# A graph layer with a fused residual and layer norm: the closing drain dropped, the bias added by VectorE, more rows fetched by the sync engine

## The chip, the cores and the metric

The kernel runs on one core of one Trainium2 chip. The time is the device time of one execution in microseconds, as the median of several runs.

## The reference

`x` is 100000 x 256 in float32; `src` and `dst` are the ends of 25000 edges, sorted by `dst`. The graph layer inside takes its number of edges and nodes from the data.

```python
ones    = 1 per edge
out_deg = max(segment_sum(ones, src), 1);  in_cnt = segment_sum(ones, dst)
t1      = x @ W1
msg     = (t1[src] + (x[src] * x[dst]) @ W2) / (sqrt(out_deg[src]) * sqrt(out_deg[dst]))
agg     = segment_sum(msg, dst)
embed   = where(in_cnt > 0, t1 + agg, 0) + b
embed   = leaky_relu(embed, 0.01)
embed   = embed / max(norm(embed), 1e-12)
out     = layernorm(x + embed)
```

A node without incoming edges gets the same constant vector for `embed`, whatever its row: leaky(b) over its norm. Only nodes with edges need gathers and matrix products.

## The kernel before, in words

The work has two parts. The **dense part** goes over all rows of `x` in 98 chunks of 1024 rows (the last has 672): load, add the constant vector, statistics, layer norm, store. VectorE adds (L761) and takes statistics (L818), ScalarE normalises (L532) and issues the store (L548), the sync engine issues the load (L321) three chunks ahead. The **pair part** handles the edges. They lie in 197 tiles of 127 edges, two tiles to a pair, 99 pairs. Its results are scattered over the rows that the dense part wrote, so no scatter may start before the last dense store has landed.

The order of the work is written out in one list, which each engine runs through: dense steps, and among them, one in five from the 34th on, the first twelve pair steps (`pairs_in` is 12); the other pairs follow behind the dense part. A pair step q holds pieces of several pairs, so that the pairs overlap:

- SyncE: loads the keys of pair q + 3 into one of three buffers once pair q's have been compared (`load_keys`, L327), and then fetches rows of sources (`fetch_rows`).
- VectorE: clamp of the norms of pair q - 6 (L873), compare of the keys for pair q + 1 (`match_keys`, L847), leaky relu of pair q - 5 in PSUM (L900), `combine(q - 2)` (L858, L859), the residual of pair q - 6 (L919), statistics of pair q - 7 (L929).
- ScalarE: copy of pair q - 4's products from PSUM (`copy_emb`, L604), then the carried row between two tiles (`carry`, L591), squares (L614), the other carried row, the transposed rows (L597), the normalised rows of pair q - 9 (L633), which releases the scatter, and the norms (L621).
- TensorE: the carried row of the first tile (`carried`, L966), the sums of pair q - 1 (`sums`, L977), transposes (L990), the carried row of the second tile, and `products(q - 3)`: one matmul that puts the bias in PSUM as three bfloat16 parts (L999) and eight float32 products on it (L1005).
- GpSimd: all indirect transfers. Before the scatters it gathers destinations and sources of the first pairs and looks up the degrees of all edges (`look_up`, L470; 394 transfers), with the sources of pairs 20 to 29 among them. Then, pair by pair: scatter of pair p (L481), sources of pair p + 28 (L451), destinations of pair p + 32 (L462), while there are any.

The sources of a few tiles don't come by GpSimd's gather. They are named in `BY_ROW`, the even tiles of six pairs (29, 42, 55, 68, 81, 94). For them the sync engine reads the row numbers into its registers, `GROUP` at a time (L387), and issues one transfer of one row for each edge (L392), `PER_PAIR` of them in a pair step, beginning 17 pairs ahead of the pair that needs them. The first row of such a tile is the carried one and isn't fetched; the first register load of a tile is therefore one shorter than the others and starts one element into the tile.

The program is one block. At its end each engine drains and all meet at semaphores (L122).

Of the kernel before, what the change touches and what calls it, by code (L numbers as in the profile page):

```python
# [19 lines left out]
def gnn_resnorm(nc, x, src, dst, w1, w2, b, out):  # L20
# [6 lines left out]
    ALU = mybir.AluOpType  # L27
# [65 lines left out]

    BY_ROW = [2 * p for p in range(29, 98, 13)]
    PER_PAIR, GROUP = 10, 16

    def batch(k):
        return range(HT * k, min(HT * (k + 1), USED))  # L100
# [21 lines left out]
    with ctx:  # L122
# [6 lines left out]
        def sem(name):  # L129
            return ctx.enter_context(nc.semaphore(name))  # L130
# [4 lines left out]
        ident = sb("ident", [P, P])  # L135
        w_sb = sb("w_sb", [P, 2, KB, D])
        eps = sb("eps", [P, 1])
        ones3 = sb("ones3", [3, P], BF16)
        bias3 = sb("bias3", [3, 2, D], BF16)

# [31 lines left out]

        with ExitStack() as shared:
            iota_i = sb("iota_i", [P, LO + HC], I32, stack=shared)
            bb = sb("bb", [P, D], stack=shared)
            csq = sb("csq", [P, D], stack=shared)
            cst = sb("cst", [P, D], stack=shared)
            cn = sb("cn", [P, 4], stack=shared)
            split_f = sb("split_f", [1, 2, D], stack=shared)
            split_h = sb("split_h", [1, 3, D], BF16, stack=shared)  # L180
            rows_i = sb("rows_i", [P, 3, 2, P], I32, stack=shared)
            rows_f = sb("rows_f", [P, 3, 2, P], stack=shared)
            rows_k = sb("rows_k", [P, 2, P], stack=shared)
            cols_i = sb("cols_i", [P, 2, TILES], I32, stack=shared)
            hilo_i = sb("hilo_i", [P, 2, 2, TILES], I32, stack=shared)
            same = sb("same", [P, TILES], stack=shared)
# [83 lines left out]
        s_sums = sem("s_sums")  # L270
        s_ab = sem("s_ab")
        s_emb = sem("s_emb")
        s_z = sem("s_z")
        s_leaky = sem("s_leaky")
        s_sq = sem("s_sq")
# [9 lines left out]
        s_done = sem("s_done")  # L285
        s_scat = sems("s_scat", 4)

        block = ctx.enter_context(nc.Block())

        def parts(c):  # L290
            return (PL, RL) if c == CHUNKS else (P, R)
# [23 lines left out]
        def _(sp):  # L315
# [25 lines left out]
                sp.dma_start(rows_i[:, k, 0, :], shifted_rows(k, 1, TOP, P)).then_inc(s_rows, 16)  # L341
            for k in range(3):
                sp.dma_start(rows_i[0:FULL, k, 1, :], shifted_rows(k, TOP + 1, FULL, P)).then_inc(s_rows, 16)
            sp.dma_start(bb[:, :], b.rearrange("(o d) -> o d", o=1).to_broadcast([P, D])).then_inc(s_bias, 16)
            sp.wait_ge(s_pads, 3)
            for k, (vec, on) in enumerate(vecs):
                last = USED - 1 - (TOP + 1)
# [47 lines left out]
            def dense_step(c):  # L395
                if is_chunk(c + AHEAD):
                    load(c + AHEAD)

            def pair_step(q):
                if is_pair(q + NK):  # L400
# [119 lines left out]
        def _(act):  # L520
# [77 lines left out]
                                     ACT.Copy).then_inc(s_xdt, 1)  # L598

            def copy_emb(q):  # L600
                act.wait_ge(s_emb, q + 1)
                if q >= NZ:
                    act.wait_ge(s_leaky, q - NZ + 1)
                nc.scalar.activation(z[:, q % NZ, :, :].rearrange("p h d -> p (h d)"), ps_e[q][:, :],  # L604
                                     ACT.Copy).then_inc(s_z, 1)
# [66 lines left out]
        def _(dve):  # L672
# [7 lines left out]
            for k, pad in enumerate((PAD_SRC, PAD_DST, PAD_DST + 1)):  # L680
                nc.vector.memset(rows_i[FULL:P, k, 1, :], pad).then_inc(s_pads, 1)
            nc.vector.memset(look[:, USED:TILES, :], 1.0)
            dve.wait_ge(s_bias, 16)
            setup(nc.vector.tensor_copy(split_h[:, 0, :], bb[0:1, :]))
            nc.vector.scalar_tensor_tensor(out=cst[:, :], in0=bb[:, :], scalar=SLOPE, in1=bb[:, :],
                                           op0=ALU.mult, op1=ALU.max).then_inc(s_leakyb, 1)
            setup(nc.vector.tensor_tensor(split_f[:, 0, :], bb[0:1, :], split_h[:, 0, :], ALU.subtract))
            setup(nc.vector.tensor_copy(split_h[:, 1, :], split_f[:, 0, :]))
            setup(nc.vector.tensor_tensor(split_f[:, 1, :], split_f[:, 0, :], split_h[:, 1, :], ALU.subtract))
            nc.vector.tensor_copy(split_h[:, 2, :], split_f[:, 1, :]).then_inc(s_split, 1)  # L690
# [171 lines left out]
            def pair_step(q):  # L862
                need = {(2 * p + 1) // LT for p in (q + 3,) if is_pair(p)} if q > 0 else {0, 1}
                need = [g for g in sorted(need) if g not in weighed]
                weighed.update(need)
                for g in need:
                    edge_weights(g)
                if is_pair(q - 6):
                    m = q - 6
                    dve.wait_ge(s_norm, m + 1)  # L870
                    if m >= NS:
                        dve.wait_ge(s_unit, m - NS + 1)
                    nc.vector.tensor_scalar(nrc[:, m % NS, :], nrm[:, m % NS, :], 1e-12, None, ALU.max).then_inc(s_clamp, 1)  # L873
                if is_pair(q - 9):
                    m = q - 9
                    dve.wait_ge(s_esd, m + 1)
                    if m >= NS:
                        dve.wait_ge(s_done, m - NS + 1)
                    nc.vector.reciprocal(ers[:, m % NS, :], esd[:, m % NS, :]).then_inc(s_ers, 1)
                for g in need:  # L880
                    edge_weights_end(g)
                if q == 0:
                    match_keys(0)
                if is_pair(q + 1):
                    match_keys(q + 1)
                if is_pair(q - 6):
                    m = q - 6
                    dve.wait_ge(s_clamp, m + 1)
                    if m >= NS:
                        dve.wait_ge(s_y, m - NS + 1)  # L890
                    nc.vector.reciprocal(unit[:, m % NS, :], nrc[:, m % NS, :]).then_inc(s_unit, 1)
                if is_pair(q - 9):
                    m = q - 9
                    dve.wait_ge(s_ers, m + 1)
                    nc.vector.scalar_tensor_tensor(out=enm[:, m % NS, :], in0=emv[:, m % NS, :, 0], scalar=-1.0,
                                                   in1=ers[:, m % NS, :], op0=ALU.mult, op1=ALU.mult).then_inc(s_enm, 1)
                if is_pair(q - 5):
                    m = q - 5
                    dve.wait_ge(s_z, m + 1)
                    nc.vector.scalar_tensor_tensor(out=ps_e[m][:, :], in0=ps_e[m][:, :], scalar=SLOPE,  # L900
                                                   in1=z[:, m % NZ, :, :].rearrange("p h d -> p (h d)"), op0=ALU.mult,
                                                   op1=ALU.max).then_inc(s_leaky, 1)
                if is_pair(q - 2):
                    combine(q - 2)
                if is_pair(q - 8):
                    m = q - 8
                    dve.wait_ge(s_est, m + 1)
                    if m >= NS:
                        dve.wait_ge(s_enm, m - NS + 1)
                        dve.wait_ge(s_esd, m - NS + 1)  # L910
                    for h in range(2):
                        last = nc.vector.bn_aggr(emv[:, m % NS, h, :], est[:, m % NS, h, :])
                    last.then_inc(s_evar, 1)
                if is_pair(q - 6):
                    m = q - 6
                    dve.wait_ge(s_unit, m + 1)
                    for h in range(2):
                        t = (2 * m + h) % KD
                        last = nc.vector.scalar_tensor_tensor(out=xd[:, t, :], in0=ps_e[m][:, h * D:(h + 1) * D],  # L919
                                                              scalar=unit[:, m % NS, h:h + 1], in1=xd[:, t, :],  # L920
                                                              op0=ALU.mult, op1=ALU.add)
                    last.then_inc(s_y, 1)
                if is_pair(q - 7):
                    m = q - 7
                    dve.wait_ge(s_y, m + 1)
                    if m >= NS:
                        dve.wait_ge(s_evar, m - NS + 1)
                    for h in range(2):
                        last = nc.vector.bn_stats(est[:, m % NS, h, :], xd[:, (2 * m + h) % KD, :])  # L929
                    last.then_inc(s_est, 1)  # L930
# [12 lines left out]
        def _(pe):  # L943
# [49 lines left out]
            def products(q):  # L993
                pe.wait_ge(s_ab, q + 1)
                if ring[q] in ring[:q]:
                    pe.wait_ge(s_y, max(k for k in range(q) if ring[k] == ring[q]) + 1)
                if q == first_on_cst:
                    pe.wait_ge(s_added, STEPS)
                nc.tensor.matmul(ps_e[q][:, :], ones3[:, :], bias3[:, :, :].rearrange("p h d -> p (h d)"),  # L999
                                 start=True, stop=False)  # L1000
                for h in range(2):
                    acc = ps_e[q][:, h * D:(h + 1) * D]
                    for m in range(2):
                        for k in range(KB):
                            last = nc.tensor.matmul(acc, ab[:, q % NA, m, h, k, :], w_sb[:, m, k, :],  # L1005
                                                    start=False, stop=(h == 1 and m == 1 and k == KB - 1))
                last.then_inc(s_emb, 1)

            def pair_step(q):
# [44 lines left out]
```

## Time and profile before

| | us |
|---|---|
| median of 3 runs | 1261.62 (1261.3 to 1262.21) |
| the profiled execution | 1261.68 |
| its span, first to last instruction | 1259.9 |
| busy: TensorE, VectorE, ScalarE, GpSimd | 753.8, 1030.9, 867.4, 948.3 |

The dense part ends at about 647 us of the span; behind it only pairs are worked on. L-numbers are lines of the kernel. Starts and lengths in the rows below are microseconds of the span. A bracket behind a row of the timeline is the idle time of its engine ahead of it and what ended it; "issue" there is time in which the engine waited for nothing that the profile shows. SPq, ACTq and POOLq are the queues (sequencers) of the sync engine, ScalarE and GpSimd. "x8" merges instructions of the same kind.

### The profile page before, as it was taken

The numbers are of one execution on the slowest core, as the hardware profiler recorded it, in microseconds if no ns is written. First come the engines' busy times: TensorE is split into PE (matmuls) and PEld (weight loads), VectorE is DVE, ScalarE is ACT, GpSimd is POOL, SyncE is SP. The second block draws the span as 40 slices with busy tenths as digits, with TensorE's granted clock in tenths as the row PEclk, the third lists the DMA queues.
The fourth block names the chain that finished last, engine by engine and source line by source line (L and its number), as shares of the span: only waits on it lengthen the run. The fifth ranks groups of instructions, "written<-read, shape, count | busy, mean of one in ns | idle before, by whom it ended". The sixth has DMA issues, their size and how long they took to land.

```text
span 1259.9 us, 18711 instructions
## 1 busy us (share of the span) xinstructions
PE 753.8 (60%) x3665; PEld 510.2 (40%) x3665; DVE 1030.9 (82%) x3336; ACT 867.4 (69%) x2192; POOL 948.3 (75%) x989
## 2 busy tenths in 40 slices
PE   3775000011132223333149999999999999999990
PEld 1442000000011112222126676766676766767670
DVE  6998999999999999999966766666666667666672
ACT  4797888878878887888876555565555665555653
POOL 6777777777777777777777777777777777777775
PEclk9998555565566666666669999999999999999996
DMA  8577999999999999999942333433344444444321
GB/s 292 174 278 244 344 416 414 404 391 377 396 387 369 390 360 357 359 367 345 355 156 86 106 109 115 118 116 121 116 121 119 123 121 123 119 121 120 115 94 69
DMA packets 88977, 293.15 MB, mean 233 GB/s; under 512 B 29946, under 2 KB 45600, under 8 KB 64030
## 3 DMA queue, kind: packets, MB, share of 16 engines
q1 hardware_dynamic: 33806, 117.34, 26.3%
q10 hardware_dynamic: 14368, 102.81, 19.8%
q0 software_dynamic: 40688, 71.81, 19.0%
q14 instruction: 85, 0.70, 0.2%
q8 instruction: 30, 0.49, 0.2%
HBM read 168.28 MB, written 128.82 MB: 236 GB/s over the span
## 4 chain that ended last, share of the span: by engine, by line
PE 42%; DVE 41%; DMA 5%; ACT 5%; issue 3%; POOL 2%; ACTq 0%; SPq 0%; POOLq 0%; DVEq 0%
PE ps L1005 23%; DVE xy L761 15%; DVE bst L818 15%; PE ps L977 7%; PE ps L966 7%; DMA out_dram<-xd,six 3%; ACT xy L532 3%; PE ps L990 3%; DVE oh_lo L739 2%; PE ps L999 2%; POOL out_dram L481 2%; PE ps L957 1%; DVE var L808 1%; DVE oh_hi L737 1%; DMA out_dram<-xy 1%
## 5 line engine op out<-in xcount | busy, mean ns | idle before, releaser
L470 POOL DMA_INDIRECT look<-degree_root_table,tix x394 | 372.5, 945 | 120.0 <-issue 119.4
L532 ACT ACTIVATE xy<-xy,nmr,rstd 128x256 f32<-128x256 f32 (+1 forms) x783 | 404.2, 587 | 35.0 <-DVE nmr L782 25.3
L1005 PE MATMUL ps<-w_sb,ab 128*128 128x256 f32 x1584 | 386.8, 399 | 0.0
L966 PE MATMUL ps<-xs,match 128*1 128x256 f32 x394 | 123.4, 396 | 424.4 <-ACT xs L591 270.9
L1005 PEld LDWEIGHTS ps<-w_sb,ab 128*128 128x128 f32 x1584 | 306.1, 198 | 65.6 <-issue 24.6
L818 DVE BATCH_NORM_STATS2 bst<-xy 128x6 f32<-128x256 f32 (+1 forms) x783 | 282.8, 402 | 0.0
L481 POOL DMA_INDIRECT out_dram<-xd,six x197 | 197.7, 1003 | 60.1 <-issue 53.4
L451 POOL DMA_INDIRECT xs<-in_x_dram,rix x191 | 188.2, 985 | 59.4 <-issue 56.1
L761 DVE TENSOR_TENSOR xy<-xy,ps 128x2048 f32<-128x2048 f32 x98 | 222.5, 2271 | 0.3 <-DMA xy<-in_x_dram 0.3
L462 POOL DMA_INDIRECT xd<-in_x_dram,rix x182 | 173.7, 955 | 55.5 <-issue 55.5
L966 PEld LDWEIGHTS ps<-xs,match 128*1 128x1 f32 x394 | 17.3, 80 | 476.4 <-issue 476.2
L604 ACT ACTIVATE z<-ps 128x512 f32<-128x512 f32 x99 | 59.2, 598 | 188.6 <-PE ps L1005 184.5
L873 DVE TENSOR_SCALAR nrc<-nrm 128x2 f32<-128x2 f32 x99 | 20.5, 207 | 140.6 <-ACT nrm L621 140.6
L977 PE MATMUL ps<-match,xs 128*128 128x128 f32 x792 | 116.4, 291 | 0.0
L977 PEld LDWEIGHTS ps<-match,xs 128*128 128x128 f32 x792 | 97.5, 194 | 43.7 <-issue 43.7
L591 ACT ACTIVATE xs<-ps 1x256 f32<-1x256 f32 x197 | 73.1, 371 | 57.4 <-PE ps L966 55.9
L858 DVE TENSOR_TENSOR ab<-ps,xdt 128x512 f32<-128x512 f32 x99 | 68.3, 690 | 49.7 <-PE ps L1005 49.5
L633 ACT ACTIVATE xd<-xd,enm,ers 128x256 f32<-128x256 f32 x198 | 106.3, 584 | 0.0
L957 PE MATMUL ps<-oh_hi,oh_lo 128*128 128x392 f16 x394 | 74.0, 350 | 30.6 <-ACT oh_hi L559 16.6
L919 DVE SCALAR_TENSOR_TENSOR xd<-ps,unit,xd 128x256 f32<-128x256 f32 x198 | 83.5, 462 | 0.0
L614 ACT ACTIVATE sq<-ps 128x256 f32<-128x256 f32 x198 | 73.7, 372 | 6.9 <-DVE ps L900 3.7
L929 DVE BATCH_NORM_STATS2 est<-xd 128x6 f32<-128x256 f32 x198 | 73.3, 411 | 0.0
(84 smaller groups left out, 911.3 us busy)
## 6 DMA issues: line engine op xcount, KB each, us to landing
xy<-in_x_dram SPq DMA_DIRECT2D x97, 1024.0 KB, 8.8
out_dram<-xy ACTq DMA_DIRECT2D x97, 1024.0 KB, 8.4
kr<-edge_keys SPq DMA_DIRECT2D x99, 128.0 KB
xs<-in_x_dram SPq DMA_DIRECT2D x762, 1.0 KB
look<-degree_root_table,tix POOLq DMA_INDIRECT x394, 6.3
out_dram<-xd,six POOLq DMA_INDIRECT x197, 2.5
xs<-in_x_dram,rix POOLq DMA_INDIRECT x191, 3.0
xd<-in_x_dram,rix POOLq DMA_INDIRECT x182, 3.6
```

The source lines that it names most:

```text
L451: nc.gpsimd.indirect_dma_start(xs[:, t % KX, :], None, x, bass.IndirectOffsetOnAxis(ap=rix[:, t, 0:1], axis=0)).then_inc(s_xsin[t % 8], 16)
L462: nc.gpsimd.indirect_dma_start(xd[:, t % KD, :], None, x, bass.IndirectOffsetOnAxis(ap=rix[:, t, 1:2], axis=0)).then_inc(s_xdin[t % 8], 16)
L470: nc.gpsimd.indirect_dma_start(look[:, t, k:k + 1], None, table, bass.IndirectOffsetOnAxis(ap=tix[:, t, k:k + 1], axis=0)).then_inc(s_look ...
L481: nc.gpsimd.indirect_dma_start(out, bass.IndirectOffsetOnAxis(ap=six[:, t, 0:1], axis=0), xd[:, t % KD, :], None, bounds_check=last_row, o ...
L532: ins = nc.scalar.activation(xy[0:pc, slot, r, :], xy[0:pc, slot, r, :], ACT.Identity, scale=rstd[0:pc, slot, r:r + 1], bias=nmr[0:pc, slo ...
L633: ins = nc.scalar.activation(xd[:, t, :], xd[:, t, :], ACT.Identity, scale=ers[:, q % NS, h:h + 1], bias=enm[:, q % NS, h:h + 1])
L761: nc.vector.tensor_tensor(rows, rows, ps_cst[0:pc, :, :].to_broadcast([pc, rc, D]), ALU.add).then_inc(s_added, 1)
L818: ins = nc.vector.bn_stats(bst[0:pc, c % 2, r, :], xy[0:pc, slot, r, :])
L957: ins = nc.tensor.matmul(hist[m][:, 0:HC], oh_lo[:, k % HB, t % HT, m * P:(m + 1) * P], oh_hi[:, k % HB, t % HT, :], start=t == 0, stop=t ...
L966: nc.tensor.matmul(ps_c, match[:, t // 2 % NM, t % 2, 0:1], xs[:, t % KX, :], start=True, stop=True).then_inc(s_csum, 1)
L977: last = nc.tensor.matmul(ps_s[q % 2][:, at:at + P], xs[:, t % KX, k * P:(k + 1) * P], match[:, q % NM, h, :], start=True, stop=True)
L1005: last = nc.tensor.matmul(acc, ab[:, q % NA, m, h, k, :], w_sb[:, m, k, :], start=False, stop=(h == 1 and m == 1 and k == KB - 1))
```

## The change

Three edits. The block is opened so that GpSimd doesn't drain at its end. For the pairs behind the dense part (12 to 98) TensorE no longer puts the bias in PSUM; VectorE adds it there, from a broadcast tile in SBUF that now lives through the whole kernel, ahead of `combine`, and ScalarE's copy waits for that. `BY_ROW` names eight tiles (of pairs 22, 30, 40, 50, 60, 70, 80, 90), the registers are loaded 32 at a time, 13 rows are fetched in a pair step, and in the dense steps that have no chunk left to load the sync engine fetches 10 rows of the first such tile.

```diff
-    BY_ROW = [2 * p for p in range(29, 98, 13)]
-    PER_PAIR, GROUP = 10, 16
+    BY_ROW = [2 * p for p in (22, 30, 40, 50, 60, 70, 80, 90)]
+    PER_DENSE, PER_PAIR, GROUP = 10, 13, 32
...
+        bb = sb("bb", [P, 1, D])
...
-            bb = sb("bb", [P, D], stack=shared)
...
-        block = ctx.enter_context(nc.Block())
+        block = ctx.enter_context(nc.Block(no_gpsimd_drain=True))
...
             def dense_step(c):
                 if is_chunk(c + AHEAD):
                     load(c + AHEAD)
+                else:
+                    fetch_rows(PER_DENSE, BY_ROW[0:1])
...
             def copy_emb(q):
-                act.wait_ge(s_emb, q + 1)
+                if q < pairs_in:
+                    act.wait_ge(s_emb, q + 1)
+                else:
+                    act.wait_ge(s_biased, q - pairs_in + 1)
...
+                if is_pair(q - 4) and q - 4 >= pairs_in:
+                    m = q - 4
+                    dve.wait_ge(s_emb, m + 1)
+                    both = ps_e[m][:, :].rearrange("p (h d) -> p h d", h=2)
+                    nc.vector.tensor_tensor(both, both, bb[:, :, :].to_broadcast([P, 2, D]), ALU.add).then_inc(s_biased, 1)
                 if is_pair(q - 2):
                     combine(q - 2)
...
-                nc.tensor.matmul(ps_e[q][:, :], ones3[:, :], bias3[:, :, :].rearrange("p h d -> p (h d)"),
-                                 start=True, stop=False)
+                if q < pairs_in:
+                    nc.tensor.matmul(ps_e[q][:, :], ones3[:, :], bias3[:, :, :].rearrange("p h d -> p (h d)"),
+                                     start=True, stop=False)
...
                             last = nc.tensor.matmul(acc, ab[:, q % NA, m, h, k, :], w_sb[:, m, k, :],
-                                                    start=False, stop=(h == 1 and m == 1 and k == KB - 1))
+                                                    start=(q >= pairs_in and m == 0 and k == 0),
+                                                    stop=(m == 1 and k == KB - 1 and (h == 1 or q >= pairs_in)))
```

## Rows read from the trace of the kernel before

**Rows 1.** Page, DMA issues: transfers, median us from issue to landing.

```profile
xs<-in_x_dram,rix POOLq DMA_INDIRECT x191, 3.0
```

**Rows 2.** Waits of GpSimd: waiting line, releaser, total us, times, longest.

```profile
POOL look L470 <- issue: 119.4, 392, 0.3
...
POOL out_dram L481 <- ACT xd L633: 1.5, 5, 0.3
```

**Rows 3.** Timeline of GpSimd at 692 to 695 us: start, length.

```profile
691.90 0.99 POOL L451 DMA_INDIRECT xs<-in_x_dram,rix  x1 [0.30 <-issue]
...
694.48 0.95 POOL L462 DMA_INDIRECT xd<-in_x_dram,rix  x1 [0.30 <-issue]
```

**Rows 4.** Timeline at the end, ScalarE's last blocks and GpSimd's scatters.

```profile
1235.36 1.08 ACT L633 ACTIVATE xd<-xd,enm,ers 128x256 f32<-128x256 f32 x2
...
1238.61 0.98 POOL L481 DMA_INDIRECT out_dram<-xd,six  x1 [0.30 <-issue]
...
1240.70 2.06 ACT L633 ACTIVATE xd<-xd,enm,ers 128x256 f32<-128x256 f32 x4
...
1248.92 0.98 POOL L481 DMA_INDIRECT out_dram<-xd,six  x1 [0.30 <-issue]
```

**Rows 5.** Line 122 behind 1240 us: ns min/median/max, first and last start.

```profile
L122 POOLq DRAIN  x1: 8071/8071/8071, 1251.6 to 1251.6; - x1
...
L122 POOLq EVENT_SEMAPHORE  x2: 17/17/17, 1259.7 to 1259.8; - x2
```

**Rows 6.** Chain of waits within one pair: start, us, what.

```profile
1155.62 3.65 PE ps L1005 x16
...
1161.84 0.32 PE ps L999
1162.16 3.65 PE ps L1005 x16
```

**Rows 7.** Timeline of one pair at 1159 to 1164 us.

```profile
1159.31 0.60 ACT L604 ACTIVATE z<-ps 128x512 f32<-128x512 f32 x1 [2.04 <-PE ps L1005]
1159.40 0.69 DVE L858 TENSOR_TENSOR ab<-ps,xdt 128x512 f32<-128x512 f32 x1 [0.52 <-PE ps L1005]
...
1159.83 0.37 ACT L591 ACTIVATE xs<-ps 1x256 f32<-1x256 f32 x1
...
1161.25 0.59 PE L966 MATMUL ps<-xs,match 128*1 128x256 f32 x2
...
1163.84 0.17 DVE L873 TENSOR_SCALAR nrc<-nrm 128x2 f32<-128x2 f32 x1 [1.57 <-ACT nrm L621]
```

**Rows 8.** The sync engine: its register loads (ns min/median/max), and its timeline.

```profile
L387 SPq TENSOR_LOAD <-source_rows x48: 1883/2052/7602, 620.8 to 1140.1; - x48
...
L387 SPq TENSOR_LOAD <-source_rows x1: 6111/6111/6111, 727.1 to 727.1; - x1
...
642.80 0.37 SPq L327 DMA_DIRECT2D kr<-edge_keys  x1
...
1102.65 0.35 SPq L327 DMA_DIRECT2D kr<-edge_keys  x1
1103.20 3.92 SPq L392 DMA_DIRECT2D xs<-in_x_dram  x10
1107.16 0.35 SPq L327 DMA_DIRECT2D kr<-edge_keys  x1
...
1125.45 0.35 SPq L327 DMA_DIRECT2D kr<-edge_keys  x1
```

**Rows 9.** Timeline around the dense stage: sync engine's loads, last store, first scatter.

```profile
409.58 0.49 SPq L327 DMA_DIRECT2D kr<-edge_keys  x1
414.20 24.20 SPq L321 DMA_DIRECT2D xy<-in_x_dram  x5
...
646.94 0.34 ACTq L548 DMA_DIRECT2D out_dram<-xy  x1
...
660.99 1.02 POOL L481 DMA_INDIRECT out_dram<-xd,six  x1 [0.30 <-issue]
```

More of the change, by code:

```diff
@@ L272, in gnn_resnorm @@
         s_emb = sem("s_emb")
+        s_biased = sem("s_biased")
         s_z = sem("s_z")
@@ L343, in _ @@
                 sp.dma_start(rows_i[0:FULL, k, 1, :], shifted_rows(k, TOP + 1, FULL, P)).then_inc(s_rows, 16)
-            sp.dma_start(bb[:, :], b.rearrange("(o d) -> o d", o=1).to_broadcast([P, D])).then_inc(s_bias, 16)
+            sp.dma_start(bb[:, 0, :], b.rearrange("(o d) -> o d", o=1).to_broadcast([P, D])).then_inc(s_bias, 16)
             sp.wait_ge(s_pads, 3)
@@ L683, in _ @@
             dve.wait_ge(s_bias, 16)
-            setup(nc.vector.tensor_copy(split_h[:, 0, :], bb[0:1, :]))
-            nc.vector.scalar_tensor_tensor(out=cst[:, :], in0=bb[:, :], scalar=SLOPE, in1=bb[:, :],
+            setup(nc.vector.tensor_copy(split_h[:, 0, :], bb[0:1, 0, :]))
+            nc.vector.scalar_tensor_tensor(out=cst[:, :], in0=bb[:, 0, :], scalar=SLOPE, in1=bb[:, 0, :],
                                            op0=ALU.mult, op1=ALU.max).then_inc(s_leakyb, 1)
-            setup(nc.vector.tensor_tensor(split_f[:, 0, :], bb[0:1, :], split_h[:, 0, :], ALU.subtract))
+            setup(nc.vector.tensor_tensor(split_f[:, 0, :], bb[0:1, 0, :], split_h[:, 0, :], ALU.subtract))
             setup(nc.vector.tensor_copy(split_h[:, 1, :], split_f[:, 0, :]))
```

## The prediction

> **What bounds the kernel now.** I read the list of waits first, for GpSimd alone. The reader is to see that nearly all its idle time is put down to "issue", 0.30 us between two instructions, and that even the waits named after another engine are 0.3 us, the same gap [rows 2]. So GpSimd goes from one indirect transfer to the next without ever being held; and the pair of gathers from 691.90 to 694.48 costs 2.58 [rows 3]. The end of the timeline says how it finishes: the last scatter starts at 1248.92, though ScalarE had its row block ready at 1242.76 (1240.70 + 2.06) [rows 4]. GpSimd's own list of work sets the time up to about 1251.4.
>
> Behind it runs TensorE, which takes 6.54 us a pair without a gap (1155.62 to 1162.16; carried row, sums, transposes, bias, products; the bias is 0.32 us of it, the products 3.65 [rows 6]). It is close behind GpSimd: the block of pair 94 is ready at 1236.44 and scattered from 1238.61, 2.17 us later, the smallest such distance of the last ten pairs (pair 98 has 6.2) [rows 4]. So a gain of GpSimd beyond 2.17 us needs TensorE's chain to be earlier too.
>
> The last view is the one line that closes the block: on GpSimd a DRAIN starts at 1251.6 and takes 8071 ns, and the closing semaphores of all engines come behind it, at 1259.7 [rows 5]. No transfer and no compute instruction runs in these 8 us.
>
> **The drain.** It goes, and the closing semaphores can follow at 1251.6. That is 8.07 us. Below nothing it can't cost. The other end is nothing saved: if what the drain waits for has to be waited for by something behind the profiled span, the 1.78 us between the span of 1259.9 and the execution's 1261.68 would grow to 9.85. The last scatter had landed when the drain began (GpSimd waits for it, and had passed that wait), so I see nothing of the kernel's that could be left; I take the full 8.07.
>
> **The sources.** The list of tiles that the sync engine fetches grows from six to eight, so GpSimd issues two gathers fewer: 2.58 us [rows 3]. Before the scatters both versions leave out one (pair 29 before, pair 22 after; gathers up to pair 29 stand there), so both savings fall behind 660.99, where the scatters start [rows 9]. GpSimd's end would be 2.58 earlier.
>
> **The bias.** For 87 of 99 pairs TensorE loses 0.32 us: 6.22 a pair, and its chain 87 x 0.32 = 27.8 us shorter if nothing else holds it. VectorE gets 87 additions of 512 columns in PSUM, each like the addition of the same size that takes 0.69 us [rows 7]. They sit between the products and the copy of the result: products end at 1159.27, VectorE's next instruction starts 0.13 later (1159.40), the copy would then start at 1160.12 instead of 1159.31, and the carried row, which stands 0.52 behind the copy on ScalarE (1159.31 to 1159.83) and takes 0.37, would be ready at about 1161.0. TensorE wants it at 1161.25 [rows 7]. 0.2 us are left, so this path hides. VectorE itself idles 1.57 us a pair ahead of the clamp of the norms and 0.52 ahead of the combine [rows 7], 2.1 together; the addition and the shorter pair take 0.69 + 0.32 = 1.0 of them. The norms follow ScalarE, at most 0.8 later than now (1160.12 - 1159.31), so VectorE comes to its next addition just about when the products end. I take 6.22 us a pair, and 6.22 + 0.69 = 6.91 as the other bound, if the addition stood wholly in the loop: 0.37 over today.
>
> **The sync engine.** This is the step that costs. A step without a register load and with ten rows takes 4.51 us (1102.65 to 1107.16), of which 0.55 stand before the first row, so a row is 0.40 [rows 8]. A tile of 127 rows now takes ten steps: 10 x 0.55 + 127 x 0.40 = 56.3 us. To it come its register loads: now one of 15 registers (6.11 us in the row shown; the others that open a tile are alike) and seven of 16 (median of all 48 loads 2.05) [rows 8]; after the change one of 31 and three of 32. The trace has neither size. Below, each costs what the nearest one costs: 6.1 + 3 x 2.05 = 12.3. Above, in proportion to registers: 12.6 + 3 x 4.1 = 24.9. The rows say that the number of registers isn't what is paid for (15 cost three times as much as 16), so I take the lower end, 68.6 us a tile, 6.86 a step. That is more than TensorE's 6.22 and even than today's 6.54: over the pairs 13 to 82, in which the sync engine fetches without a pause, it becomes the slowest of the three.
>
> It is still not what ends last. The keys that it fetches in step q are for pair q + 3, so it may fall almost three pairs behind. Step 13 starts at 642.80 [rows 8]; seven tiles later, at 642.8 + 7 x 68.6 = 1123.0, it issues the keys of pair 86, which are compared some 3 us later (an estimate from the 3.0 us that a gather takes to land [rows 1]): 1126.0. Today that point is at 1125.45 (counted by steps of 6.54 from one keys' transfer to the next) [rows 8], so TensorE's chain is then 0.6 late. By pair 94 the missing bias gives back 8 x 0.32 = 2.6, so it is 2.0 us early there, the distance to GpSimd is 2.17 + 2.0 = 4.2, and GpSimd's 2.58 is covered with 1.6 to spare. From there every further microsecond that a tile's loads cost is 7 us of the chain.
>
> The Trainium skill has a rule against this change: Runtime: NRT & Kernel Launch, section Instruction fetch mechanics, puts a register load at about 200 ns a register, in bulk too. By it a tile's loads would be 6.2 + 3 x 6.4 = 25.4 us, like the upper end. The trace doesn't bear it out: it would give 3.2 for 16 registers where 2.05 stand, and 3.0 for 15 where 6.11 stand.
>
> **The dense stage.** Tile 44 is fetched there, 13 rows in each of the pair steps 5 to 11. The sync engine pauses 4.6 us between the keys at 409.58 and the next load at 414.20 [rows 9]; 13 rows and a load of 31 need some 5.2 + 6.1 = 11.3, so a chunk's load leaves up to 7 us late, about what it has in hand. I count 0 for it and 4 us as the bound. It would be hidden: the last store is issued at 646.94 and GpSimd comes to the wait for the stores at about 660.7 [rows 9], TensorE's start has the margin named.
>
> **The sum** for the profiled execution: 1261.68 - 8.07 - 2.58 = 1251.0 (span 1249.2). It stands 0.06 above the median of 1261.62, which I neglect.
>
> **Rivals.** (1) The sync engine's register loads cost more than today's, and it sets the pace of the pairs. For: the size isn't in the trace, 15 registers already take 6.1, and the margin is 1.6 us over seven tiles. Against: 15 against 16. Break-even with before is where the loads of a tile cost (2.58 + 8.07 + 1.6) / 7 = 1.75 us over my 12.3. With each 32 as two loads of 16 and 31 as 15 and 16 it is 20.5, that is 7 x 8.2 - 1.6 = 56 us: 1307, slower. At the upper end 7 x 12.6 - 1.6 = 87: 1338. A load of 31 that costs one more step of 1.5 us gives 7 x 1.5 - 1.6 = 9: 1260. (2) The drain's time comes back behind the span: 1261.68 - 2.58 = 1259.1. For: nobody sees what it waits for. Against: at its start all transfers have landed. (3) The additions stand in the loop of the pairs. For: the 0.2 us that ScalarE's carried row has left. Against: VectorE's 2.1 us. At 6.91 the chain would be 82 x 0.37 = 30 us late at pair 94, so the end at 1261.68 - 8.07 - 2.17 + 30 = 1281, slower; it decides from 6.54 a pair, and 6.66 is the break-even (10.2 us over 82 pairs). (4) Chunk loads late in the dense stage shift the sync engine's step 13: 4 us cost 4 - 1.6 = 2.4, which gives 1253.4.
>
> **Chances.** The forecast, 1249.5 to 1252.5, 0.55. Rival 1 0.21, of which 0.04 faster, 0.02 no change and 0.15 slower. Rival 2 0.10 (it lies at the edge of what can be told: 0.08 faster, 0.02 no change). Rival 3 0.05, of which 0.02 faster and 0.03 slower. Rival 4 0.09, faster. Faster by over 0.2% (2.5 us, about what a measurement of this kernel can tell) is then 0.78, within it 0.04, slower 0.18. The range goes from 1249.5 to 1270, which leaves out the dear part of rivals 1 and 3 (0.15) and little below.
>
> **What would show it.** Right: a span near 1249.2 with 1.8 us around it; GpSimd's waits still all 0.3 us; no DRAIN of microseconds; 189 gathers of sources; TensorE's pair at 6.8 to 6.9 with idle time between 670 and 1120 and at 6.2 to 6.3 behind it; register loads of about 6.1 and 2.05 us. Wrong: loads of 32 at 2.6 or more; GpSimd waiting for ScalarE's blocks at the scatters for microseconds; waits of the compare for keys long before pair 40; or a total that exceeds the span by some 10 us.

## The result, and the profile after

The changed kernel takes 1359.17 us (median of 4, 1356.5 to 1363.0), the kernel before beside it 1261.46. The ratio is 1.0778, with an interval of 1.0759 to 1.0797: 98 us slower, where 10.6 us faster had been forecast, and far outside the range.

The page of the changed kernel, its span, the granted clock of TensorE in 40 slices and GpSimd's gathers of sources:

```profile
span 1356.9 us, 19373 instructions
PEclk9997555555666666666799788998989989899997
xs<-in_x_dram,rix POOLq DMA_INDIRECT x189, 2.9
```

There are 189 gathers where [rows 1] has 191, and the execution's 1358.68 stands 1.8 us over the span, as before. From the 21st slice on, where only pairs are left, the granted clock is below 0.9 in eight of 20 slices. TensorE is kept waiting there: between 700 and 1200 us it is busy for 411 of the 500 us, where the kernel before has it busy for all 500, at a clock of 1.00.

The end, GpSimd's last scatter from the timeline and its entries at the line that closes the block (ns min/median/max, first and last start):

```profile
1354.03 0.98 POOL L484 DMA_INDIRECT out_dram<-xd,six  x1 [0.30 <-issue]
...
L122 POOLq EVENT_SEMAPHORE  x2: 17/17/17, 1356.7 to 1356.8; - x2
...
L122 POOLq COMPARE_BRANCH  x1: 38/38/38, 1356.5 to 1356.5; - x1
```

There is no DRAIN between the branch and the semaphores, 0.2 us apart, where [rows 5] has 8.07.

The waits (who waited for whom: total us, times, longest):

```profile
POOL out_dram L484 <- ACT xd L639: 113.0, 35, 7.0
...
DVE match L853 <- DMA kr<-edge_keys: 99.7, 29, 11.8
...
DVE xy L767 <- DMA xy<-in_x_dram: 11.0, 2, 9.2
```

GpSimd, which waited for no block before [rows 2], now waits 113 us for them. VectorE waits 99.7 us for the keys that the sync engine loads, a wait that the kernel before doesn't have at all. And in the dense stage VectorE waits for chunks. The keys and the chunks come from the sync engine, and the blocks come late if the keys do; so all three point to it.

Its register loads, all 32, then one of 31 registers, one of 32, and the first one in the dense stage:

```profile
L388 SPq TENSOR_LOAD <-source_rows x32: 3602/3856/16139, 412.3 to 1213.4; - x32
...
L388 SPq TENSOR_LOAD <-source_rows x1: 13649/13649/13649, 738.7 to 738.7; - x1
...
L388 SPq TENSOR_LOAD <-source_rows x1: 3844/3844/3844, 766.2 to 766.2; - x1
...
L388 SPq TENSOR_LOAD <-source_rows x1: 16139/16139/16139, 412.3 to 412.3; - x1
```

A load of 31 takes 13.6 us and one of 32 takes 3.8, against 6.1 for 15 and 2.05 for 16 in [rows 8]. The sync engine's timeline, around a tile's first step and at the first step behind the last tile:

```profile
654.39 1.45 SPq L328 DMA_DIRECT2D kr<-edge_keys  x2
...
738.21 0.35 SPq L328 DMA_DIRECT2D kr<-edge_keys  x1
752.49 4.77 SPq L393 DMA_DIRECT2D xs<-in_x_dram  x12
757.31 0.36 SPq L328 DMA_DIRECT2D kr<-edge_keys  x1
...
1168.19 0.35 SPq L328 DMA_DIRECT2D kr<-edge_keys  x1
1168.73 5.14 SPq L393 DMA_DIRECT2D xs<-in_x_dram  x13
1173.92 0.35 SPq L328 DMA_DIRECT2D kr<-edge_keys  x1
1174.46 9.23 SPq L393 DMA_DIRECT2D xs<-in_x_dram  x13
1183.74 0.35 SPq L328 DMA_DIRECT2D kr<-edge_keys  x1
...
1231.37 17.62 SPq L328 DMA_DIRECT2D kr<-edge_keys  x6
```

Step 23 begins at 738.21 and step 83 at 1231.37: (1231.37 - 738.21) / 6 = 82.2 us for ten steps, without a pause. A step of 13 rows takes 5.73 us without a register load (1168.19 to 1173.92) and 9.82 with one of 32 (1173.92 to 1183.74), so such a load adds 4.1 us to its step, 0.3 more than its own 3.8. Step 13 is the second transfer of the first row, at 655.5 (654.39 + 1.45 - 0.35), against 642.80 in [rows 8].

### The profile page after: what moved, and what is told of

Its sections match the earlier page's. It is cut to its first block, busy times and chain, and to the rows that moved or that the text cites. A ratio compares the mean times of both kernels' runs of the same rounds, so it can differ in the third digit from the quotient of the medians.

```text
span 1356.9 us, 19373 instructions
## 1 busy us (share of the span) xinstructions
PE 759.1 (56%) x3578; PEld 523.8 (39%) x3578; DVE 1080.5 (80%) x3423; ACT 857.2 (63%) x2192; POOL 945.6 (70%) x987
## 3 DMA queue, kind: packets, MB, share of 16 engines
q1 hardware_dynamic: 34314, 117.60, 24.8%
## 4 chain that ended last, share of the span: by engine, by line
DVE 38%; SPq 32%; issue 17%; POOL 4%; ACT 4%; DMA 2%; PE 2%; ACTq 0%; POOLq 0%; DVEq 0%
SPq L393 18%; DVE xy L767 14%; DVE bst L824 14%; SPq L388 12%; POOL out_dram L484 4%; ACT xy L535 3%; DVE oh_lo L745 3%; SPq L328 2%; DVE oh_hi L743 1%; DMA xy<-in_x_dram 1%; DMA out_dram<-xy 1%; DVE var L814 1%; PE ps L1018 1%; PE ps L968 1%; DVE rstd L833 1%
## 5 line engine op out<-in xcount | busy, mean ns | idle before, releaser
L977 PE MATMUL ps<-xs,match 128*1 128x256 f32 x394 | 126.8, 406 | 523.5 <-ACT xs L594 368.1
L1018 PE MATMUL ps<-w_sb,ab 128*128 128x256 f32 x1584 | 413.1, 420 | 0.0
L1018 PEld LDWEIGHTS ps<-w_sb,ab 128*128 128x128 f32 x1584 | 325.4, 211 | 93.1 <-issue 27.1
L853 DVE TENSOR_SCALAR match<-kr,cols,weight 128x128 f32<-128x128 f32 x198 | 61.0, 362 | 105.6 <-DMA kr<-edge_keys 99.7
L913 DVE TENSOR_TENSOR ps<-ps,bb 128x512 f32<-128x512 f32 x87 | 60.4, 694 | 28.7 <-PE ps L1018 25.4
L594 ACT ACTIVATE xs<-ps 1x256 f32<-1x256 f32 x197 | 71.3, 362 | 7.1 <-PE ps L977 4.7
```

What stands on the lines that cost most here:

```text
L977: nc.tensor.matmul(ps_c, match[:, t // 2 % NM, t % 2, 0:1], xs[:, t % KX, :], start=True, stop=True).then_inc(s_csum, 1)
```

## The experiments

**Which loads are dear.** The kernel before with eleven register loads of various starts and sizes where the sync engine has nothing left to do.

```diff
+            probes = ((0, 16), (1, 15), (0, 15), (1, 16), (0, 32), (1, 31), (0, 8), (0, 4), (0, 1), (4, 16), (2, 16))
+            for k, (at, size) in enumerate(probes):
+                _, values = nc.values_load_multi_w_load_instructions(
+                    src_rows[100 * P + at:100 * P + at + size] ...)
+                sp.dma_start(probed[0:1, k:k + 1], x[bass.ds(values[-1], 1), 0:1]).then_inc(s_probed, 16)
```

A first version had no transfer behind the loads:

> The kernel before with eleven register loads added on the sync engine behind its last work (it idles some 65 us there); they go into registers that nothing reads. Start element in a tile and number of registers: (0,16) (1,15) (0,15) (1,16) (0,32) (1,31) (0,8) (0,4) (0,1) (4,16) (2,16). Theory A (the start decides: a load from an element that is not at a multiple of some block is read register by register, 0.4 us each; an aligned one in blocks): (0,16) 2.0, (0,32) 3.8, (1,15) 6.2, (1,31) 13, but (0,15) about 2 to 2.4 and (1,16) about 6.6; (4,16) near 2, (2,16) near 6.6 or in between. Theory B (the number decides: 16 and 32 are read in blocks, 15 and 31 singly): (0,15) 6.2, (1,16) 2.0. Theory C (a load is cut into pieces of a power of two): (0,8), (0,4), (0,1) each cost about what one piece costs, (0,15) the four pieces of it, 6.2. The kernel's time stays at 1261.5 in all three.

Its registers had no reader, the loads are missing from the trace, and it told nothing but a time of 1260.9. The second version:

> The kernel before with eleven register loads added on the sync engine behind its last work, each followed by a 4-byte transfer from a row that its last register names, so that the loads are issued (those of the kernel without such a use were not). Start element in a tile and number of registers: (0,16) (1,15) (0,15) (1,16) (0,32) (1,31) (0,8) (0,4) (0,1) (4,16) (2,16). Theory A (the start decides: a load that doesn't start at a block is read register by register, 0.4 us each): (0,16) 2.0, (0,32) 3.8, (1,15) 6.2, (1,31) 13, (0,15) 2 to 2.4, (1,16) 6.6. Theory B (the number decides): (0,15) 6.2 and (1,16) 2.0. Theory C (pieces of a power of two, each the same): (0,8), (0,4), (0,1) cost alike and (0,15) four times as much. (4,16) and (2,16) tell the size of the block in A. The time stays at 1261.5.

The loads in its trace, in the order of the list:

```profile
L429 SPq TENSOR_LOAD <-source_rows x1: 1876/1876/1876, 1182.4 to 1182.4; - x1
L429 SPq TENSOR_LOAD <-source_rows x1: 6055/6055/6055, 1184.8 to 1184.8; - x1
L429 SPq TENSOR_LOAD <-source_rows x1: 2794/2794/2794, 1191.4 to 1191.4; - x1
L429 SPq TENSOR_LOAD <-source_rows x1: 6438/6438/6438, 1194.6 to 1194.6; - x1
L429 SPq TENSOR_LOAD <-source_rows x2: 3667/5052/6438, 1194.6 to 1201.5; - x2
L429 SPq TENSOR_LOAD <-source_rows x1: 12539/12539/12539, 1205.7 to 1205.7; - x1
L429 SPq TENSOR_LOAD <-source_rows x1: 1220/1220/1220, 1218.7 to 1218.7; - x1
L429 SPq TENSOR_LOAD <-source_rows x1: 702/702/702, 1220.4 to 1220.4; - x1
L429 SPq TENSOR_LOAD <-source_rows x1: 679/679/679, 1221.5 to 1221.5; - x1
L429 SPq TENSOR_LOAD <-source_rows x1: 1932/1932/1932, 1222.7 to 1222.7; - x1
L429 SPq TENSOR_LOAD <-source_rows x1: 6473/6473/6473, 1225.1 to 1225.1; - x1
```

The row marked x2 holds two loads, the one of the row above it (6438 ns) and the fifth of the list: (0, 32) takes 3667 ns. The start decides, so theory A holds: 16 registers cost 1.88 us from element 0 and 1.93 from element 4, but 6.44 from element 1 and 6.47 from element 2. One register and four from element 0 cost the same (0.68, 0.70), eight 1.22.

A sum that I fitted to these rows is 0.3 us + 0.39 us for each read, where a read is four registers if the load starts at a multiple of four, and one register otherwise: (0, 15) has three reads of four and three of one, 0.3 + 6 x 0.39 = 2.6 against 2.79; (1, 31) has 31, 12.4 against 12.54. It meets ten rows within 0.15 us and gives 3.4 for (0, 32), 0.25 too little. The "reads" are my reading of the sums; the trace shows a load as a whole. Theory B falls by (0, 15) and (1, 16), theory C by (0, 8) against (0, 4). The time of this kernel, one run, was 1264.0 against 1261.2; I don't read that difference.

**The parts alone.** The drain alone left out of the kernel before:

> The kernel before with the drain alone left out. Theory (the drain is pure waiting at the end): 8.1 us less, 1253.4. Rival (what it waits for is waited for behind the span): 1261.5, with some 10 us between span and time.

Measured 1252.82 against 1261.58, ratio 0.9929 (0.9915 to 0.9942). The span ends with GpSimd's semaphores 0.2 us behind its branch, and the profiled time stands 1.8 us over the span: nothing comes back behind it. Drain and additions together, rows as before:

```diff
-    BY_ROW = [2 * p for p in (22, 30, 40, 50, 60, 70, 80, 90)]
-    PER_DENSE, PER_PAIR, GROUP = 10, 13, 32
+    BY_ROW = [2 * p for p in range(29, 98, 13)]
+    PER_PAIR, GROUP = 10, 16
```

> The changed kernel with the fetched rows as before (six tiles, ten rows a step, 16 registers a load): drain out and additions on VectorE are left. Theory (the sync engine is the whole loss): like the drain alone, 1253.4, since GpSimd issues the same transfers; TensorE's chain ends some 20 us earlier, at 6.2 to 6.3 us a pair, so GpSimd's distance to it grows from 2.2. Rival (the additions stand in the loop of the pairs): pairs of over 6.54 us, up to 6.91, and 1265 to 1281.

Measured 1253.41, ratio 0.9934 (0.9921 to 0.9948), the same as the drain alone. Its trace shows TensorE's pair, and the last blocks against the last scatter:

```profile
1127.26 0.59 PE L975 MATMUL ps<-xs,match 128*1 128x256 f32 x2
...
1133.48 0.59 PE L975 MATMUL ps<-xs,match 128*1 128x256 f32 x2
...
1215.91 2.06 ACT L637 ACTIVATE xd<-xd,enm,ers 128x256 f32<-128x256 f32 x4
...
1247.81 0.98 POOL L482 DMA_INDIRECT out_dram<-xd,six  x1 [0.30 <-issue]
```

6.22 us a pair, and the last block is ready 29.8 us ahead of its scatter, where it was 6.2 in [rows 4]. The additions are hidden, and TensorE's chain gains 23.6 us of distance of the 27.8 that 87 missing matmuls of 0.32 promise.

The rows alone, with drain and bias matmul as before:

> The kernel before with the eight tiles, 13 rows a step and loads of 32 alone; drain and bias matmul as before. Theory (the sync engine's 82.3 us a tile set the pace): the change's 1359.2 plus the drain's 8.1 and some 16 pairs x 0.32 = 5 at the end, 1372. Rival (the additions share in the loss): clearly less, by their part.

Measured 1363.22, ratio 1.0806 (1.0789 to 1.0822): the whole loss, though 9 us under the 1372 of my sum. The sum had 5 us for the bias at the end, which don't show: from step 83 to the end of the span it is 1359.9 - 1226.2 = 133.7 us, the 125.5 of the changed kernel and the drain. The other 4 lie ahead of that, as step 83 begins 5.1 us earlier than in the changed kernel; the runs don't show why. The changed kernel with the bias matmul instead of the additions:

> The changed kernel with the bias matmul for all pairs as before and no additions: the rows and the drain of the change alone. Theory (the sync engine sets the pace and the additions lie beside it): 1359, and not less than 1355. Rival (the additions stand in the loop of the pairs): less by their 87 x 0.69 = 60, or a good part of it.

Measured 1360.55, ratio 1.0765 (1.0749 to 1.0782), beside 1.0778: no difference. The additions have no part in the loss.

**The loads of the changed kernel.** Aligned: the first load of a tile begins at the carried row's number.

```diff
-                            src_rows[t * P + e:t * P + e + size] ...
-                        rows.extend(values)
+                            src_rows[t * P + first:t * P + first + GROUP] ...
+                        rows.extend(values[e - first:])
```

> The changed kernel with the first load of a tile begun at the tile's first element, the carried row's number among its 32 registers and unused; nothing else. A tile's loads would be 4 x 3.8 = 15.2 instead of 24.7 us and a tile 71.3 + instead of 82.3. Theory (the sync engine's time per tile sets the pace): keys of pair 86 at 643 + 7 x 71.3 = 1142 instead of 1231, 17 us late against before, seen in the end as 15: 1253 + 15 = 1268. Rival (something else of the fetch, the 1016 transfers or their contention, slows the pairs): well above 1290.

Measured 1286.26, ratio 1.0197 (1.0168 to 1.0226). 73 of the 98 us are gone with one edit of an address. The 18 us above my 1268 are in the trace: step 83 begins at 1158.6 instead of 1142, because step 13 begins at 648.9 (6 later) and a tile takes 72.8, not 71.3: each load adds 4.1 us to its step, and I had counted 3.8. With loads of 16 in place of 32:

> The changed kernel with loads of 16 registers instead of 32, still eight tiles and 13 rows a step. A tile's loads would be 6.3 + 7 x 2.05 = 20.6 and a tile 76.7 us. Theory (the time per tile sets the pace, all of it by its loads): 7 x 5.6 = 39 us less than the changed kernel, and some 5 less of lateness from the dense stage: 1315. Rival (larger loads are as cheap as smaller ones per row, the rows are the cost): 1359.

Measured 1327.35 (two runs), ratio 1.0521 (1.05 to 1.0542), 32 us less than the changed kernel. Its first load of a tile has 15 registers from element 1 and takes 6.2 us instead of 13.4, and the rest of the tile costs a little more. I had expected 44 less. The trace has step 83 at 1201.1: a tile takes 78.3 us, not 76.7, as eight loads add more to their steps than their own time, and step 13 is 2.6 us earlier, not 5. The direction and most of the size follow from the loads.

**The tile in the dense stage.** Seven tiles, without that of pair 22:

```diff
-    BY_ROW = [2 * p for p in (22, 30, 40, 50, 60, 70, 80, 90)]
+    BY_ROW = [2 * p for p in (30, 40, 50, 60, 70, 80, 90)]
...
-                else:
-                    fetch_rows(PER_DENSE, BY_ROW[0:1])
```

> The changed kernel without the tile of pair 22, so the sync engine fetches nothing in the dense stage; seven tiles, loads of 31 and 32 as in the changed kernel. In it step 13 of the sync engine began at 655.5 and step 83 at 1231.4. Theory (start of step 13 plus seven times 82.3 us, and 125.4 from there to the end): step 13 at 642.8 again, step 83 at 1219, 12.7 less: 1346.5. Rival (the tile in the dense stage costs nothing, the start is late for another reason): 1359.

Measured 1346.72, ratio 1.0659 (1.0642 to 1.0675), as forecast, though step 13 begins 2.1 us later than I had expected. Its timeline of the sync engine:

```profile
644.89 0.33 SPq L328 DMA_DIRECT2D kr<-edge_keys  x1
...
1219.40 6.59 SPq L328 DMA_DIRECT2D kr<-edge_keys  x4
```

From step 83 to the end it is 1346.4 - 1219.4 = 127.0 us; in the changed kernel 125.5, in the aligned one 1284.0 - 1158.6 = 125.4. The span is the sync engine's step 83 plus about the same time (125.2 to 127.0), in all kernels without the drain that it bounds. What made the late start is in the changed kernel's own trace: the dense stage's first load of registers kept the sync engine from 412.3 to 428.4, and VectorE stood for its chunk:

```profile
439.58 2.29 DVE L767 TENSOR_TENSOR xy<-xy,ps 128x2048 f32<-128x2048 f32 x1 [9.20 <-DMA xy<-in_x_dram]
...
657.84 0.34 ACTq L551 DMA_DIRECT2D out_dram<-xy  x1
```

The last store of the dense part, the second row, is issued at 657.84, 10.9 us later than in [rows 9]. Of the 12.7 us by which step 13 is late, 10.6 go with the tile (644.9 without it) and 6.6 with aligned loads alone (648.9), where the first load in the dense stage takes 6.8 us instead of 16.1. These are single traces, and step 13 lies between 653.2 and 658.4 in the three kernels with the changed kernel's loads and tiles, so the shares are rough.

**A version that gains.** Aligned loads of 32, 12 rows a step, tiles eleven steps apart:

```diff
-    BY_ROW = [2 * p for p in (22, 30, 40, 50, 60, 70, 80, 90)]
-    PER_DENSE, PER_PAIR, GROUP = 10, 13, 32
+    BY_ROW = [2 * p for p in (22, 30, 41, 52, 63, 74, 85, 96)]
+    PER_DENSE, PER_PAIR, GROUP = 10, 12, 32
```

> The changed kernel with aligned loads of 32, 12 rows a step, and tiles of pairs 22, 30, 41, 52, 63, 74, 85, 96, eleven steps apart. A tile takes 11 x 0.41 + 52 + 15.2 = 71.8 us, 6.5 a step. Theory: the keys are then never late enough (of pair 93 at 1146 to 1149, where before had 1171), GpSimd is the bound again, with two gathers less than the kernel without drain: 1253.0 - 2.6 = 1250.4. Rival (what is fetched in the dense stage, or the additions, keep TensorE's chain behind GpSimd): 1253 or more.

Measured 1250.43, ratio 0.9910 (0.9893 to 0.9926). Its waits, and the end of its timeline:

```profile
DVE match L854 <- DMA kr<-edge_keys: 21.8, 14, 2.2
...
1234.49 2.06 ACT L640 ACTIVATE xd<-xd,enm,ers 128x256 f32<-128x256 f32 x4
...
1245.77 0.98 POOL L485 DMA_INDIRECT out_dram<-xd,six  x1 [0.30 <-issue]
```

VectorE still waits 21.8 us for keys in all, but the last block is ready at 1236.55 and scattered from 1245.77, so GpSimd is the bound again. From its first scatter to its last it takes 585.2 us (660.59 to 1245.77), against 588.0 in the kernel with drain and additions (659.81 to 1247.81): the two gathers are gone from its list. In the time it is 1250.4 against 1253.4, but the two intervals of the ratio (0.9893 to 0.9926 and 0.9921 to 0.9948) overlap, so the runs don't settle that part of the gain. The same without the additions:

> The kernel with aligned loads and eight tiles eleven steps apart (1250.4), but with the bias matmul as before and no additions. TensorE's pair is 6.54 again. Theory (before it was 2.2 us of distance at pair 94 against GpSimd's 2.6): 0.4 us more than with the additions, 1250.9, if the sync engine's steps of 6.6 don't hold the chain further; they do a little, since 7 x 73 from 649 gives the keys of pair 93 at 1163 where before had 1171, so the additions' gain is not needed. Rival (without the shorter pair the chain is the bound): 1254 to 1260.

Measured 1253.39, ratio 0.9922 (0.9909 to 0.9936). GpSimd's waits for blocks (total us, times, longest):

```profile
POOL out_dram L484 <- ACT xd L636: 1.8, 6, 0.3
```

The intervals overlap, so whether the additions bring anything here stays open. The rival's 1254 or more was not reached, and no wait for a block is longer than 0.3 us: the chain is not the bound without the additions either.

## Why the prediction was wrong, point by point

- **GpSimd as the bound, TensorE 2.17 us behind.** Right for the kernel before: without rows, both kernels end with GpSimd's list, and drain and additions together bring no more than the drain.
- **The drain, 8.07 us and nothing behind the span.** Right; alone it gave 8.8 us by the medians, with an interval of 7.3 to 10.7 (ratio times 1261.58).
- **Two gathers, 2.58 us.** Right in the trace: 189 gathers, and a list of GpSimd's that is 2.8 us shorter where the sync engine kept up (1.5 us shorter, 586.5, without the additions). In the time they aren't told apart from noise there (1250.4 against 1253.4), and in the changed kernel they bring nothing.
- **The additions, hidden, 6.22 us a pair.** Right, to the hundredth, in the kernel with the old rows, though the chain gained 23.6 us of distance and not 27.8; no effect where the sync engine bounds.
- **The sync engine, 68.6 us a tile.** Here it failed. Its parts without the loads were right: a step of 13 rows was 0.55 + 13 x 0.40 = 5.75 by them and takes 5.73. The term that was mis-sized is the register loads: 12.3 us assumed, 13.4 + 3 x 3.8 = 24.8 measured, and with some 0.3 us a load beside it 82.2 a tile. From that the prediction's path failed too: the sync engine was to fall behind by less than TensorE's chain could take, and it set the time. I had chosen the lower end because 15 registers cost three times as much as 16 and concluded that number isn't what is paid for. The number is paid for, and the start of the load sets at what rate: 3.67 us for 32 from element 0, 12.5 for 31 from element 1; both bounds lay in the text and the measured value is the upper one (24.9).
- **Step 83 at 1123.0.** It came at 1231.4, 108.4 later: 7 x (82.2 - 68.6) = 95 for the loads, and 12.7 for the late start.
- **The dense stage, counted at 0, bound 4 us.** Also mis-sized, for the larger part by the same cause: the load of 31 takes 16.1 us there, the bound had assumed 6.1. Taking the tile away gave 12.5 us back (15 by the ratios).
- **The rule of margins** (every microsecond beyond 1.6 is seen in the end) was right: rival 1 at its upper end gave 1338, and with the start 12.7 late and 7 x 1.0 us for what a tile takes over that end (82.2 against 81.2) it is 1358, against 1359.2.
- **Chances.** Rival 1 had 0.21, and its dear part (0.15 with that of rival 3) lay outside the range. The sum had a spare of 1.6 us against a term between 12.3 and 24.9 us that counts seven times; that alone asked for a range up to 1338.
- **The Trainium skill's rule** (Runtime: NRT & Kernel Launch, Instruction fetch mechanics: about 200 ns a register) gave an estimate of 25.4 us a tile for the loads, close to the 24.8 measured as a sum, though neither kind of load is near it here: 0.12 us a register from element 0 (3.8 for 32), 0.40 to 0.44 from element 1.

## What to carry to other kernels

When one engine is relieved by handing its work to a queue that issues it piece by piece, write that queue's step out in full, with every register load, and compare it with the period of the pipeline; a step that is 1.7 us longer than that period (8.22 against 6.54 here) is paid some seventy times. Where the dear part of the step has a size that the trace doesn't show and the margin is small against its bounds, the bounds are the range. Load runs of registers from an aligned address, even if the first value isn't needed: here loads from elements 0 and 4 were cheap and those from 1 and 2 dear.

## What the runs showed of the hardware

- What a load of 4-byte values into the sync engine's registers costs depends on where it starts: 16 take 1.88 us from element 0 and 1.93 from element 4, but 6.44 from element 1 and 6.47 from element 2; 32 from element 0 take 3.67 and 31 from element 1 12.5 in the probe, 13.0 to 13.6 in the pairs of the changed kernel. The probe's rows fit 0.3 us and 0.39 us for each four registers from element 0 or 4, or for each single one from 1 or 2, within 0.25 us.
- In the dense stage the same load of 31 took 16.1 us.
- GpSimd's closing drain took 8.07 us (7.66 in the kernel with the rows alone) with every transfer landed, and leaving it out cost nothing elsewhere.
- TensorE's granted clock fell to a mean of 0.91 between 700 and 1200 us when it was busy for 411 of these 500 us, from 1.00 before; at the two levels of 1.2 and 2.4 GHz that is about a fifth of the time at the lower. Up to step 83 the sync engine runs without a pause, so the slower TensorE cost nothing there; behind it the mean is 0.93, and no run shows what that cost.
